# The second attention's keys and values, made pair by pair inside the first feed-forward layer

## What was changed

The keys and values of the second attention, which need only the context, are made in the first feed-forward layer: the context is compressed and the keys rotated ahead of the first gate product (the rotation by GpSimd), and tile t of the eight then makes pair t of the heads between its own products. The weights' loads stand at the beginning of the program. The two heads' projections take one half of the array's rows each, where one head after the other was projected before. To free banks, the transposes of a tile go through one bank in two halves, the down product writes to the bank of the normalised rows' turn, and ScalarE evacuates heads, keys and values (VectorE evacuated the values before). The loops over batches are unrolled. Cut to its core, the diff is:

```diff
+        hidT = scratch.take([P, I0 // P, P])
...
-        hidT = scratch.take([P, I0 // P, P])
...
+        attn_region.restart()
+        l1_keys = attn_region.take([QC1, B, H1, SK])
+        l1_vals = attn_region.take([P, B, H1 // 2, D])
...
-        ht_ps = bank(5, 2)
+        ht0_ps = bank(5)
+        y0_ps = bank(0)[:, 0:D]
+        kvT_ps = bank(6)[:, 0:CT]
+        kr_ps = bank(7).rearrange("p (a n) -> p a n", a=2)
+        kvh_ps = [bank(6 + k).rearrange("p (a n) -> p a n", a=2) for k in range(2)]
+        keys_ps = bank(6).rearrange("p (a n) -> p a n", a=2)
+        vals_ps = bank(6, 2)
...
             sp.dma_start(f0_down[:, :, :], A["f0_down"]).then_inc(s_f0_load, 16)
...
+            for dst, name in zip((l1_kvc, l1_kr, l1_uk, l1_uv, l1_uqT, l1_wo, l1_dq, l1_qr), l1_names):
+                sp.dma_start(dst, A[name]).then_inc(s_l1_load, 16)
+            sp.dma_start(seg_i[:, :], A["seg"]).then_inc(s_l1_load, 16)
+            for dst, name in ((l1_cos_sin, "l1_cos_sin"), (key_at, "key_at"), (key_last, "key_last")):
+                sp.dma_start(dst, A[name]).then_inc(s_l1_load, 16)
...
-            with pool.Fori(0, B - 1) as i:
-                ln_gpsimd(pool, i + 1 + B)
+            pool.wait_ge(s_l1_load, 16 * L1_LOADS)
+            pool.wait_ge(s_kr_out, 1)
+            for a in range(2):
...
+            pool.wait_ge(s_krdiag, 2)
+            pool.tensor_tensor(krot[:, 0, :], krot[:, 0, :], krot[:, 1, :], ALU.add).then_inc(s_krdiag, 1)
+            pool.wait_ge(s_krdiag, 3)
+            for b in range(B):
+                pool.tensor_tensor(krdiag[:, b, :, :], krot[:, 0:1, b * SK:(b + 1) * SK].to_broadcast([P, 2, SK]),
+                                   half_of[:, :].unsqueeze(2).to_broadcast([P, 2, SK]), ALU.mult).then_inc(s_krdiag, 1)
+            for b in range(1, B):
+                ln_gpsimd(pool, b + B)
...
+            def turn_kept(t, half):
+                if half:
+                    pe.wait_ge(s_ht_a, t + 1)
+                else:
+                    pe.wait_ge(s_kept, t + 2)
+                    pe.wait_ge(s_ht, t + 1)
+                for g in range(4):
+                    at = (4 * half + g) * P
+                    ins = pe.transpose(ht0_ps[:, g * P:(g + 1) * P], hid[:, at:at + P], ident[:, :])
+                ins.then_inc((s_htT_a, s_htT)[half], 1)
+
+            def down(t):
+                pe.wait_ge(s_turn_out, turns.now())
+                pe.wait_ge(s_ht, t + 2)
...
                 for g in range(I0 // P):
-                    ins = pe.transpose(ht_ps[:, g * P:(g + 1) * P], hid[:, g * P:(g + 1) * P], ident[:, :])
-                ins.then_inc(s_htT, 1)
-
...
                 pe.wait_ge(s_ln_norm, b + B + 1)
+                if b:
+                    pe.wait_ge(s_res, NT + TB * b - 1)
...
-            def batch(i, more):
-                up(i, 1, 0)
-                turn_kept(i, 0)
-                up(i, 1, 1)
-                if more:
-                    turn(i + 1)
-                down(i, 0)
-                if more:
-                    pe.wait_ge(s_turn_out, turns.now())
-                    gate(i + 1, 0)
-                    up(i + 1, 0, 0)
-                turn_kept(i, 1)
-                if more:
-                    up(i + 1, 0, 1)
-                down(i, 1)
-                if more:
-                    gate(i + 1, 1)
...
+            def heads_of(g):
+
+                if g:
+                    pe.wait_ge(s_vals_out, g)
+                else:
+                    pe.wait_ge(s_kr_out, 1)
+                for n, w in enumerate((l1_uk, l1_uv)):
+                    for a in range(2):
+                        rows = slice(KC1 * a, KC1 * a + KC1)
+                        ins = pe.matmul(kvh_ps[a][:, n, :], w[rows, g * HD1:(g + 1) * HD1], kvT[rows, :], start=True, stop=True)
+                ins.then_inc(s_kvh, 1)
+
+            def keys_of(g):
+                pe.wait_ge(s_kvh_out, g + 1)
+                for a in range(2):
+                    ins = pe.matmul(keys_ps[0:QC1, a, :], l1_uqT[:, 2 * g + a, :], kv_h[:, (2 * g + a) % 4, 0, :],
+                                    start=True, stop=True)
+                ins.then_inc(s_keys, 1)
+
+            def values_of(g):
+                pe.wait_ge(s_keys_out, g + 1)
+                for b in range(B):
+                    for a in range(2):
+                        ins = pe.matmul(vals_ps[SK * a:SK * a + SK, b * D:(b + 1) * D],
+                                        kv_h[:, (2 * g + a) % 4, 1, b * SK:(b + 1) * SK], l1_wo[:, 2 * g + a, :],
+                                        start=True, stop=True)
+                ins.then_inc(s_vals, 1)
+
+            compress_context()
             pe.wait_ge(s_f0_load, 32)
             pe.wait_ge(s_res, NT + 1)
             turn(0)
+            rotary_keys()
             pe.wait_ge(s_turn_out, turns.now())
-            gate(0, 0)
-            up(0, 0, 0)
-            up(0, 0, 1)
-            gate(0, 1)
-            with pe.Fori(0, B - 1) as i:
-                turns.loop(i, 1)
-                batch(i, True)
-            turns.end_loop(B - 1)
-            batch(B - 1, False)
+            gate(0)
+            up(0, 0)
+            up(0, 1)
+            heads_of(0)
+            gate(1)
+            for t in range(NT):
+                if t + 1 < NT:
+                    up(t + 1, 0)
+                turn_kept(t, 0)
+                if t + 1 < NT:
+                    up(t + 1, 1)
+                turn_kept(t, 1)
+                if t:
+                    heads_of(t)
+                if t % TB == 0 and t + TB < NT:
+                    turn(t // TB + 1)
+                down(t)
+                keys_of(t)
+                if t + 2 < NT:
+                    gate(t + 2)
+                values_of(t)
...
+            def turned_out(t, half):
+                if half:
+                    act.wait_ge(s_htT, t + 2)
+                else:
+                    act.wait_ge(s_htT_a, t + 1)
+                    act.wait_ge(s_fy, t + 1)
+                act.activation(hidT[:, 4 * half:4 * half + 4, :].rearrange("p g q -> p (g q)"), ht0_ps, ACT.Copy)\
+                   .then_inc((s_ht_a, s_ht)[half], 1)
+
+            def heads_out(g):
+                act.wait_ge(s_kvh, g + 1)
+                act.activation(kv_h[:, 2 * (g % 2):2 * (g % 2) + 2, :, :].rearrange("p h a n -> p (h a n)"), bank(6, 2),
+                               ACT.Copy).then_inc(s_kvh_out, 1)
...
+            def keys_out(g):
+                act.wait_ge(s_keys, g + 1)
+                act.activation(l1_keys[:, :, 2 * g:2 * g + 2, :].rearrange("p b a k -> p a b k"),
+                               keys_ps[0:QC1, :, :].rearrange("p a (b k) -> p a b k", b=B), ACT.Copy).then_inc(s_keys_out, 1)
+
+            def values_out(g):
+                act.wait_ge(s_vals, g + 1)
+                act.activation(l1_vals[:, :, g, :], vals_ps.rearrange("p (b n) -> p b n", b=B), ACT.Copy).then_inc(s_vals_out, 1)
...
+            tanh(0)
+            heads_out(0)
+            magnitude(0)
+            for t in range(NT):
+                if t + 1 < NT:
+                    tanh(t + 1)
+                turned_out(t, 0)
+                turned_out(t, 1)
+                if t:
+                    heads_out(t)
+                if t % TB == 0 and t + TB < NT:
                     turn_evac(act, turns, xT)
-                magnitude(i, 1)
-                if more:
-                    tanh(i + 1, 0)
-                turned_out(i, 1)
-                if more:
-                    magnitude(i + 1, 0)
-
-            turn_evac(act, turns, xT)
-            tanh(0, 0)
-            magnitude(0, 0)
-            with act.Fori(0, B - 1) as i:
-                turns.loop(i, 1)
-                batch(i, True)
-            turns.end_loop(B - 1)
-            batch(B - 1, False)
+                if t + 1 < NT:
+                    magnitude(t + 1)
+                keys_out(t)
+                values_out(t)
...
+            def add(t):
+                dve.wait_ge(s_fy, t + 2)
+                dve.scalar_tensor_tensor(out=x[:, t, :], in0=y0_ps, scalar=gates[:, 1:2], in1=x[:, t, :],
+                                         op0=ALU.mult, op1=ALU.add).then_inc(s_res, 1)
...
+            def masks():
+                dve.wait_ge(s_l1_load, 16 * L1_LOADS)
+                st.done(dve.tensor_copy(seg, seg_i[:, :]))
...
+            masks()
+            times_gate(0)
+            times_up(0)
+            compare(0)
+            for t in range(NT):
+                select(t)
+                if t + 1 < NT:
+                    times_gate(t + 1)
+                    if t % TB == 0 and t + TB < NT:
+                        normalise(t // TB + 1)
+                    if t % TB and t:
+                        add(t - 1)
+                    times_up(t + 1)
+                    compare(t + 1)
+                else:
+                    add(t - 1)
+                if t % TB:
+                    add(t)
...
-
-
-
-            head_kv(0)
-            head_kv(1)
```

(237 more changed lines are left out.)

28 lines of the change are left out of this document (3 added, 25 removed).

## The computation

```python
def _L0_ffn_ref(x, w_gate, w_up, w_down):
    ...
    h = jax.nn.silu(jnp.einsum('bsh,hi->bsi', x, w_gate)) * jnp.einsum('bsh,hi->bsi', x, w_up)
    h_sparse = _sparsify_2to4(h)
    return jnp.einsum('bsi,ih->bsh', h_sparse, w_down)

def _L1_xattn_ref(q, kv, seg_id, W_kvc, W_dq, W_uq, W_qr, W_uk, W_kr, W_uv, W_o):
    ...
    kv_c = kv @ W_kvc
    q_c = q @ W_dq
    ...
    k_nope = (kv_c @ W_uk).reshape(b, lk, H, HD)
    v = (kv_c @ W_uv).reshape(b, lk, H, HD)
    k_rope = kv_c @ W_kr
    ...
    scores = (jnp.einsum('bhqd,bkhd->bhqk', q_nope, k_nope) + jnp.einsum('bhqr,bkr->bhqk', q_rope, k_rope)) * scale
    ...
x = x + jnp.tanh(g_ffn[0]) * _L0_ffn_ref(_layernorm(x, axis=-1), L0_ffn_w_gate, L0_ffn_w_up, L0_ffn_w_down)
x = x + jnp.tanh(g_xattn[1]) * _L1_xattn_ref(_layernorm(x, axis=-1), ctx_2048, itok_BxS_0_1023, L1_xattn_W_kvc, ...)
```

## Baseline

| | |
|---|---|
| time, median of 3 | 1134.54 us |
| the profiled execution's own time | 1128.98 us |
| its span | 1127.2 us |
| TensorE, matmul (PE) | 819.4 us busy, 73% |
| TensorE, weight load (PEld) | 568.3 us busy, 50% |
| VectorE (DVE) | 674.6 us busy, 60% |
| ScalarE (ACT) | 372.6 us busy, 33% |
| GpSimd (POOL) | 305.0 us busy, 27% |
| gate and up products (L649) | 60.4 us in 128 records |

### One profiled run, no edit

One profiled execution on the slowest core, in us unless ns is written; L12 is line 12 of the kernel. 1 busy time (PEld: TensorE's weight loads), 2 busy tenths in 40 slices (PEclk: granted clock), 3 DMA queues, 4 the chain that ended last, 5 costly groups with the idle time before them and its releaser, 6 DMA issues.

```text
span 1127.2 us, 15490 instructions
## 1 busy us (share of the span) xinstructions
PE 819.4 (73%) x5378; PEld 568.3 (50%) x5378; DVE 674.6 (60%) x1773; ACT 372.6 (33%) x914; POOL 305.0 (27%) x368
## 2 busy tenths in 40 slices
PE   7896988597888965876789799898885354155660
PEld 4672555465667754764445455455443132145550
DVE  3554777422566646434668789788777886732221
ACT  2331222131111111221277566767762332111110
POOL 2400000001122203543513331243221222047763
PEclk9998999688899986999789899999895655578886
DMA  6005000100000036795200000000008400124446
GB/s 226 1 1 176 1 0 0 33 1 1 1 1 1 1 115 211 247 265 179 79 1 2 10 1 12 1 2 2 1 2 349 150 0 1 75 59 79 78 78 141
DMA packets 30726, 72.77 MB, mean 65 GB/s; under 512 B 6806, under 2 KB 17751, under 8 KB 29148
## 3 DMA queue, kind: packets, MB, share of 16 engines
q1 hardware_dynamic: 22204, 56.61, 14.4%
q0 software_dynamic: 8448, 15.21, 6.9%
HBM read 57.63 MB, written 14.17 MB: 64 GB/s over the span
## 4 chain that ended last, share of the span: by engine, by line
PE 38%; DVE 23%; issue 23%; POOL 7%; ACT 5%; DMA 4%; SPq 1%; DVEq 0%; POOLq 0%; ACTq 0%
DVE attn_region L2053 4%; PE psum L1377 4%; PE psum L1827 3%; PE psum L1870 2%; PE psum L1024 2%; PE psum L1052 2%; PE psum L1853 2%; POOL scratch L1775 2%; PE psum L1033 2%; PE psum L1386 2%; PE psum L1036 1%; PE psum L982 1%; ACT attn_region L1981 1%; POOL scratch L2772 1%; POOL l_sums L2780 1%
## 5 line engine op out<-in xcount | busy, mean ns | idle before, releaser
L1981 ACT ACTIVATE attn_region<-attn_region 128x256 f32<-128x256 f32 x256 | 126.8, 497 | 36.0 <-DVE attn_region L2058 35.7
L1870 PE MATMUL psum<-ident,attn_region 128*128 128x128 f32 x640 | 107.7, 293 | 19.9 <-DVE scratch L2071 12.6
L2053 DVE CUSTOM_DVE_ANT_0 attn_region<-psum,attn_region 128x256 f32<-128x256 f32 x256 | 93.0, 419 | 36.2 <-PE psum L1853 29.9
L1870 PEld LDWEIGHTS psum<-ident,attn_region 128*128 128x128 f32 x640 | 69.9, 145 | 73.3 <-issue 59.2
L1427 DVE SCALAR_TENSOR_TENSOR scratch<-scratch,psum 128x256 f32<-128x256 f32 x36 | 15.2, 422 | 130.6 <-ACT scratch L1414 130.6
L201 POOL TENSOR_TENSOR ln_rstd<-ln_mv,minus_half 128x2 f32<-128x2 f32 x20 | 14.1, 706 | 291.4 <-DVE ln_mv L185 291.3
L649 PE MATMUL psum<-ffn_region,xT 128*128 128x512 f32 x128 | 60.4, 619 | 0.7 <-ACT xT L216 0.7
L2071 DVE COPY scratch<-psum 128x512 f32<-128x512 f32 x80 | 55.0, 688 | 7.6 <-PE psum L1870 7.5
L2780 POOL DMA_INDIRECT l_sums<-ffn_region,scratch x32 | 50.6, 1580 | 26.3 <-DVE ffn_region L2905 18.7
L1775 POOL TENSOR_TENSOR scratch<-attn_region 128x512 f32<-128x512 f32 x16 | 20.4, 1273 | 132.6 <-ACT attn_region L1984 131.1
L1891 PE MATMUL psum<-scratch,attn_region 128*32 128x128 f32 x1024 | 55.5, 289 | 0.9 <-ACT scratch L1997 0.9
(11 more groups left out here) (382 smaller groups left out, 1903.0 us busy)
## 6 DMA issues: line engine op xcount, KB each, us to landing
ffn_region<-in_f_experts_dram SPq DMA_DIRECT2D x33, 384.0 KB, 5.7
attn_region<-in_f_experts_dram SPq DMA_DIRECT2D x4, 3072.0 KB, 20.3
l_expert_rows<-prob SPq DMA_DIRECT2D x16, 256.0 KB, 4.5
ffn_region<-in_f_w_dram SPq DMA_DIRECT2D x1, 2048.0 KB, 11.0
attn_region<-in_l_wo_dram SPq DMA_DIRECT2D x1, 2048.0 KB, 15.0
attn_region<-in_l_w_dram SPq DMA_DIRECT2D x1, 1536.0 KB, 6.8
ffn_region<-in_f_gate_dram SPq DMA_DIRECT2D x1, 1408.0 KB, 6.2
attn_region<-in_l_w_dram SPq DMA_DIRECT2D x4, 256.0 KB, 4.5
```

Source lines behind the costliest of these rows:

```text
L1870: ins = pe.transpose(l2_pt_ps[n % 2][:, t * P:(t + 1) * P], l2_prob[:, u % 2, t, g * P:(g + 1) * P], ident[:, :])
L1981: ins = act.activation(ps, ps, ACT.Exp, bias=l2_neg[:, u % 2, r, g:g + 1], accum_out=l2_sum[:, j, h:h + 1])
L2053: st.mark(dve.tensor_tensor_reduce(out=l2_prob[:, u % 2, g, r * S:(r + 1) * S], in0=l2_sc[g][:, r * S:(r + 1) * S], in1=l2_mask[:, b % 2, ...
```

## A guess before measuring

The prediction took TensorE to become the limit of each first feed-forward tile. From 1134.5 us it took off 52.2 for the block and added 20 for seven tiles and 3.5 for last tile and start: 1106 us, range 1096 to 1116.

## On the chip

Faster: a run takes 2.6% less time than it did.

The changed kernel takes 1108.38 us (median of four runs, 1107.5 to 1109.37), the kernel before 1138.36 us beside it. The ratio is 0.9738, 95% interval 0.9701 to 0.9774: faster by 2.6%. The profiled execution took 1109.23 us, its span 1107.4 us.

What follows compares the result with a forecast made beforehand.

Steps and rivals of the forecast that it cites:

- The block that goes: Between the last residual and the second attention's first normalisation: 52.2 us of making keys and values, all on the path, disappear.
- TensorE becomes the limit: In the first feed-forward layer's tiles: 3.86 us added to about 12 gives 15.9 to 16 us, seven tiles 20 us more.
- The halved head products: In each tile: four head products on two halves of the array's rows take 0.95 us, half of about 1.9.
- The tail: At the layer's end: the last tile's keys and values, which the queries wait for, cost another 2 to 3 us.
- Compressing the context and rotating the keys: At the layer's start: the compression and rotation cost under 1 us; the key rotation hides behind the first gate products.
- The way to no gain: In each tile: evacuations and waits enter the round trip, 6.5 us, returning 52 us, about 1136 us; within 2% had 0.19.
- its start of 1134.5 us: Whole kernel before the change: the time of 1134.5 us from which the forecast's savings and costs were counted.

## Review

### Why the prediction was right

**The main cause of the measured time.** The second attention's keys and values stood as a block on the path, and now fill a layer in which TensorE had gaps. In the traces, the time from the layer's last residual to the second attention's first transposes fell from 54.85 us (213.98 to 268.83) to 4.31 us (238.67 to 242.98). TensorE's timeline before, the start of the block and those transposes (start, duration, work, wait in brackets):

```profile
217.20 1.08 PE L948 MATMUL psum<-ctxT,attn_region 128*64 128x256 f32 x4 [3.68 <-DMA scratch<-in_key_last_dram]
...
268.83 0.63 PE L209 MATMUL psum<-ident,xn 128*128 128x128 f32 x4 [4.33 <-DVE xn L195]
```

The layer grew by 17.0 us (125.4 to 142.4), or 15.6 against a second trace of the kernel before. That saves 33.6 us between the first attention's end and those transposes in this pair of traces, and 35.8 against the second trace; with the new weights' loads held back to 60 us it was about 30 and 32. By the timed medians the kernel gained 30.0 us, 1138.36 to 1108.38. With the pairs alone taken out of the tiles and put behind the last one, everything else of the change kept, it took 1159.36 us, in a block that had one set of banks only. So packed heads and early weights gave no gain in that place. The old block with these two alone was not run; from its rows they could have saved it about 10 us of the 50.5, an estimate: 3.2 us from the last residual to its first product, which waited for a load, and 0.86 us for each of eight pairs. Most of the gain is the place.

**The block that goes, forecast at 52.2 us: right.** It was read as the stretch between the last residual and the next normalisation, and TensorE was busy for 46.84 us of it. 50.5 us were saved to the transposes. Of the small remainder 0.5 us is the last residual itself, which that stretch holds; the rest is the last pair's values, which the second attention must await: the handover, from the last residual to those transposes, takes 4.31 us where normalising alone took 3.06. The stretch was not all work at full speed: its granted clock was 0.87, and its first two pairs ran at about half speed, 0.85 us for a head product that later took 0.43.

**TensorE becomes the limit, at 15.9 to 16 us a tile and 20 us over seven: right.** From the first tile's transposes to the last tile's, seven periods took 111.2 us (120.25 to 231.46), 15.89 each, against 92.3 us (112.95 to 205.22), 13.18 each: 18.9 us more. The stretch before: length, busy TensorE, weight load, VectorE, ScalarE, GpSimd (x instructions), granted clock, DMA share, GB/s:

```profile
112.95:205.22 92.27, 77.90 (x281) 47.53 (x281) 73.10 (x147) 22.27 (x23) 2.07 (x3) 0.96 0.00 0
```

TensorE was busy for 77.90 us of it, and is for 105.29 of the 111.2 now. A tile without the transposes of the next batch's normalised rows (a turn) is 15.36 us with TensorE busy throughout and VectorE for 10.27. Tripling the head products there, 1.73 us more, made the tile 1.76 us longer, which is what a limit does. That the figure came out within 0.1 us is partly luck. The forecast added 3.86 us to about 12 us of TensorE's work a tile; two tiles before held 23.51 us, which gives 11.76, and so 15.6. Measured are 15.0 us of work a tile and 0.85 us of waits, which the forecast did not have. The 2.9 us a tile by which it came to 20 us for seven doesn't follow from 15.9 to 16 less 13.2 either, which is 2.7 to 2.8 and 19 to 20 us.

Two things inside the average were not foreseen and cancel in part. Tiles with a turn take 17.34 us: besides the turn itself, TensorE waits 0.53 us for the normalised rows, and 0.69 us for their evacuation, since the down product shares a bank with the turn. The last period is only 12.92 us, with TensorE busy for 10.12, because no gate or up product of a ninth tile stands in it; it had been charged at the full rate.

**The halved head products, estimated at 0.95 us a pair: right.** The four products that project a pair of heads took 1.06 us on two halves of the array's rows, 1.92 us in turn before. With keys and values a pair costs TensorE 3.80 us; 3.86 were forecast.

**The tail, forecast at 2 to 3 us more: the term that was mis-sized.** It took the last pair's keys and values, products of 1.03 and 1.88 us, as wholly on the path. It left out that they run beside the last residual and the next normalisation, and it left out the clock. From the last tile's transposes to the last residual it took 7.2 us where it had taken 8.8; with the handover's 1.2 us more the tail cost nothing. These two stretches, before and after, with the same columns:

```profile
205.22:213.98 8.76, 7.18 (x24) 5.61 (x24) 0.76 (x2) 1.02 (x1) 0.00 (x0) 0.65 0.01 2
231.46:238.70 7.24, 6.55 (x36) 5.13 (x36) 0.82 (x2) 2.22 (x3) 0.00 (x0) 1.00 0.01 2
```

The granted clock was 0.65 and is 1.00. Chain that ended last (start, duration, work; rows that only issue are left out), two rows of the last tile before, then the last tile after, down to the second attention's transposes:

```profile
205.22 1.98 PE psum L668 x8
208.30 5.23 PE psum L675 x16
...
231.46 0.67 PE psum L732 x4
232.16 0.61 ACT scratch L834
232.81 0.66 PE psum L732 x4
233.46 1.06 PE psum L770 x8
234.53 3.65 PE psum L740 x16
238.18 0.88 PE psum L776 x4
239.08 0.60 ACT attn_region L844
239.72 1.97 PE psum L784 x16
241.72 1.03 ACT attn_region L849
242.98 0.64 PE psum L209 x4
```

The last down product took 5.23 us and now takes 3.65. That part is of this trace: with the new weights' loads held back, the same tile was granted 0.81, its down product took 4.65 us, and the tail 8.9. With the pairs taken out again, the last down product took 6.25 us. Compressing the context and rotating the keys, forecast at under 1 us, cost nothing that shows: from the first attention's last residual to the first tile's transposes it took 23.9 us, and 24.3 before.

**The way to no gain, 6.5 us a tile: it did not come.** It let the three evacuations of a pair and their waits enter the round trip in which one tile of hidden values goes from TensorE through ScalarE and VectorE and back. ScalarE is busy for 5.67 of the 15.36 us of a tile without a turn, and the evacuations lie beside down and gate products; TensorE waits for none of them in such a tile.

**What stays open.** The traces' spans differ by 19.8 us only, against 33.6 in the stretch that the change touches and 30.0 in the medians. Between 19.8 and 33.6 lie 7.7 us of the first attention, which ended at 88.6 us in one trace of the kernel before, at 97.5 in another and at 96.3 after, and 6.0 us behind the second attention's first transposes, where the same instructions took 864.4 us after and 858.4 before, and 855.7 to 860.2 us in four other traces. That these parts differ between executions is shown; what sets them in one is not. So it is also partly luck that the forecast of 1106 us lies 2.4 us from the measured 1108.38: its parts sum to a gain of 28.7 us, its start of 1134.5 us became 1138.36 with one more run, and the stretches of the traces show a gain between about 30 and 36.

### What to carry to other kernels

Work that depends on nothing near it can go under a stage in which its engine waits for another. Price it by that engine's busy time there: here TensorE had 11.1 of 13.2 us a tile, so 3.8 us put in cost 2.7 and a block of 50 us became 17. After such a move the engine that had slack can be the limit, and a wait that a shared bank puts on it is then paid: here 0.69 us in each tile with a turn. Compare stages, not only spans, of two traces before a difference is put down to the change.

### What the runs showed of the hardware

TensorE's speed at the start differs between executions of one kernel: two products of 256 columns took 1.13 us from 13.7 us on in one trace of the kernel before (2.4 GHz of its two levels), and 2.08 us (1.2 GHz) up to 19 us in another. TensorE had been busy with the same products in both. The Trainium skill, TensorE: Matmul & The Clock Gate, Part 1, says that the number of slow products at the start varies between runs of the same kernel; these traces agree. The granted clock of 13 to 24 us reads 1.00 in both, so there the durations, not that column, tell the speed. The start made 3.7 us of the 8.9 by which the second of these traces ended its first attention later; most of the rest came from 39 to 55 us, where the granted clock was 0.89 in the one and 0.60 in the other.

In the layer's last tile, from its transposes to the last residual, the granted clock was 0.65 and 0.60 in two traces of the kernel before, where TensorE had waited 6.13 us for VectorE ahead of it. With the pairs in the tiles it was 1.00 in two traces and 0.81 in a third, after a wait of 2.1 us in all three. So filling the gaps went with more of the clock, but did not secure it. A chain of short products that waited for an evacuation after each, three to a pair, was granted 0.68, and its values took 3.70 us in five pairs of eight instead of 1.88. Work that alternates with waits can cost more than the same work packed between other products, beyond the waits themselves.
